# Probabilities as the stationary operand of the value products, and every causal mask of the transposed scores added by TensorE

**Profiler page.** How to read it: one execution, slowest core, us unless ns; L and a number is a source line. 1 busy time by engine, 2 the same in 40 slices (tenths; PEclk the granted TensorE clock), 3 DMA queues, 4 the chain that set the end, 5 groups by cost and what they waited for, 6 DMA issues and landing times.

```text
span 442.2 us, 10504 instructions
## 1 busy us (share of the span) xinstructions
PE 389.9 (88%) x3222; PEld 343.8 (78%) x3222; DVE 339.2 (77%) x862; ACT 173.1 (39%) x377; POOL 210.3 (48%) x376
## 2 busy tenths in 40 slices
PE   4362987999999999999999999999999999999870
PEld 4352786979798888979797979889897979797850
DVE  5568656788887978888888888797888886876564
ACT  6551334343434334343434343443434353435300
POOL 6265133433646454564646364545456464344314
PEclk9659799999999999999999999999999999999996
DMA  5297862929376784939393948777493939701000
GB/s 148 71 201 117 139 111 75 168 73 144 84 142 108 130 115 118 122 98 156 88 160 81 146 88 146 100 130 110 114 133 92 152 89 156 106 1 33 1 13 24
DMA packets 145828, 47.33 MB, mean 107 GB/s; under 512 B 104349, under 2 KB 142113, under 8 KB 145802
## 3 DMA queue, kind: packets, MB, share of 16 engines
q1 hardware_dynamic: 139898, 42.68, 59.9%
q10 hardware_dynamic: 5184, 2.36, 2.8%
q0 software_dynamic: 720, 1.97, 1.6%
HBM read 30.73 MB, written 14.68 MB: 103 GB/s over the span
## 4 chain that ended last, share of the span: by engine, by line
PE 77%; DVE 7%; issue 5%; SPq 3%; DMA 2%; ACT 2%; ACTq 2%; POOL 1%; DVEq 0%; POOLq 0%
PE ps_pv L967 35%; PE ps_ab L952 6%; PE ps_ab L941 6%; PE ps_m L886 5%; PE ps_m L885 5%; PE ps_m L887 5%; PE ps_ab L924 4%; DVE row_max L743 3%; PE ps_m L898 3%; PE ps_n L988 2%; DMA q_diag<-plain_parts 1%; PE ps_n L1038 1%; DVE inv_den L757 1%; ACTq L590 1%; ACT k_diag L511 1%
## 5 line engine op out<-in xcount | busy, mean ns | idle before, releaser
L967 PE MATMUL ps_pv<-probs,v_diag 128*128 128x192 f32 (+3 forms) x1024 | 187.1, 319 | 1.9 <-ACT probs L555 1.9
L555 ACT ACTIVATE probs<-ps_ab 128x512 f32<-128x512 f32 (+1 forms) x176 | 97.5, 559 | 166.8 <-PE ps_ab L941 160.5
L967 PEld LDWEIGHTS ps_pv<-probs,v_diag 128*128 128x128 f32 x1024 | 145.9, 191 | 7.8 <-ACT probs L555 2.8
L743 DVE TENSOR_REDUCE row_max<-ps_ab 128x2 f32<-128x512 f32 (+3 forms) x176 | 108.9, 632 | 16.0 <-PE ps_ab L952 15.6
L952 PE MATMUL ps_ab<-k_plain,q_diag 128*128 128x192 bf16 (+3 forms) x512 | 64.8, 240 | 0.0
L941 PE MATMUL ps_ab<-q_plain,k_diag 128*128 128x192 bf16 (+3 forms) x512 | 64.7, 234 | 0.0
L924 PE MATMUL ps_ab<-mask_a_bf,ident_bf 128*128 128x128 bf16 (+2 forms) x176 | 44.7, 254 | 20.4 <-DVE row_max L743 10.3
L448 POOL COPY v_diag<-v_rows 64x128 f32<-64x128 f32 x64 | 25.2, 394 | 66.3 <-PE ps_pv L967 44.0
L924 PEld LDWEIGHTS ps_ab<-mask_a_bf,ident_bf 128*128 128x128 bf16 x176 | 17.6, 100 | 33.1 <-DVE row_max L743 18.1
L722 DVE TENSOR_REDUCE y_sel<-ps_m 128x128 f32<-128x1024 f32 x30 | 36.6, 1219 | 7.6 <-PE ps_m L898 7.6
L952 PEld LDWEIGHTS ps_ab<-k_plain,q_diag 128*128 128x128 bf16 x512 | 36.9, 101 | 5.2 <-issue 0.3
(11 more groups left out here) (162 smaller groups left out, 737.1 us busy)
## 6 DMA issues: line engine op xcount, KB each, us to landing
plain_parts<-rot SPq DMA_DIRECT2D x180, 64.0 KB, 2.0
k_plain<-plain_parts SPq DMA_DIRECT2D x16, 384.0 KB, 3.8
q_diag<-plain_parts SPq DMA_DIRECT2D x32, 192.0 KB, 5.0
q_plain<-plain_parts SPq DMA_DIRECT2D x16, 384.0 KB, 6.1
k_diag<-plain_parts SPq DMA_DIRECT2D x32, 192.0 KB, 6.6
x_in<-in_L_attn_x_dram SPq DMA_DIRECT2D x16, 128.0 KB, 5.9
x_res<-in_L_attn_x_dram SPq DMA_DIRECT2D x16, 128.0 KB, 3.0
out_dram<-y_out POOLq DMA_DIRECT2D x15, 128.0 KB, 2.6
```

The costliest lines, as they stand in the source:

```text
L555: act.activation(probs[:, k % PR, 0:cols], ps_b[k % 2][:, 0:cols], ACT.Exp, scale=SCALE)\
L743: last = dve.tensor_reduce(row_max[:, NBLK - 1 - j, groups[0]:groups[-1] + 1], scores[:, :, col:col + width(j)], AX.X, ALU.max)
L967: mm = pe.matmul(ps_pv[:, g // 4, BLK * j:S], v_diag[q][:, j, 128 * g:128 * g + 128], probs[:, k % PR, col:col + width(j)], start=(j == 0 ...
```

**Timings so far.**

| engine | busy us | share of the span | instructions |
|---|---|---|---|
| PE (TensorE products) | 389.9 | 88% | 3222 |
| PEld (weight loads, which overlap PE) | 343.8 | 78% | 3222 |
| DVE (VectorE) | 339.2 | 77% | 862 |
| ACT (ScalarE) | 173.1 | 39% | 377 |
| POOL (GpSimd) | 210.3 | 48% | 376 |

**Computes.**

```python
q, k, v = (x @ w + b for w, b in ((wq, bq), (wk, bk), (wv, bv)))      # 16 heads of 8; rope on q and k
scores = jnp.einsum('bhqd,bhkd->bhqk', q, k) / jnp.sqrt(8.0) + causal  # -1e9 above the diagonal
attn = jax.nn.softmax(scores, axis=-1)
y = jnp.einsum('bhqk,bhkd->bhqd', attn, v).reshape(B, S, 128) @ wo + bo
x = layernorm(x + y)
# experts: argmax of softmax(x @ wg), the first 512 tokens of each expert are kept
x = layernorm(x + gate * (x @ W[e].T + b[e]))
```

**Change tried.** The operands of the value products change places. Each holds a 128 x 128 tile of float32 probabilities and moves 18 columns of values (8 features and a column of ones for each head of a pair) or 36, so that `ps_acc` has queries on partitions. The transposed scores are divided anew into 10 chunks of 512 columns, five for each half of the head pairs, and a step has 14 slots. Four value tiles stand in each slot, one behind each quarter of the slot's score and maxima products; in slots 9 and 12 they stand together. The mask is added by a product in all chunks of scores that need one; the cuts on VectorE are gone. ScalarE copies each half of the accumulator out, VectorE adds the two parts of the later query rows, and the normalised rows are transposed by TensorE ahead of the output projection.

```diff
-CHUNKS (11 of the transposed scores) ... CUT_LATE = [k for k, (blocks, _) in enumerate(CHUNKS) if blocks[0] >= 2]
+B_CHUNKS = [(kind, h) for h in range(2) for kind in ("first", "rest", "last_first", "third", "second")]
+NCH = len(B_CHUNKS)
 B_SLOT, PV_SLOT, SLOTS = 2, 4, NCH + 4
+MID_SLOT = PV_SLOT + NCH // 2
...
+def score_parts(chunk):                  # (key block, pair, first query, queries, column)
+    kind, h = chunk
+    if kind in ("first", "last_first"):
+        g = HALF * h + (0 if kind == "first" else 2)
+        return [(0, g, 0, S, 0), (0, g + 1, 0, S, S)]
+    if kind == "second":
+        return [(1, HALF * h + i, 128, 128, 128 * i) for i in range(HALF)]
+    if kind == "third":
+        return [(2, HALF * h + i, 128, 128, 128 * i) for i in range(HALF)]
+    return [part for i in range(HALF)
+            for part in ((3, HALF * h + i, 192, BLK, 128 * i), (1, HALF * h + i, 64, BLK, 128 * i + BLK))]
+MASK_PITCH = {"first": S, "last_first": S, "third": 128, "rest": BLK}
...
 # ScalarE: at slot 9 with h = 0, at the last slot with h = 1
+            def copy_half(c, h):
+                after(act, "pv_ready", c, NCH, NCH // 2 * (h + 1))
+                after(act, "normed", c)
+                cols = slice(HALF * GC * h, HALF * GC * h + HALF * GC)
+                for t in range(2):
+                    at = 64 - 64 * t
+                    act.activation(pv_rest[64:128, t, cols], ps_acc[at:at + 64, 2 + t, :, :].rearrange("p g c -> p (g c)"),
+                                   ACT.Copy)
+                act.activation(pv_main[:, :, cols], ps_acc[:, 0:2, :, :].rearrange("p a g c -> p a (g c)"), ACT.Copy)\
+                    .then_inc(s_["pv_copied"], 1)
...
+                    if slot == 3 and has(d):
+                        after(act, "at_ready", d, 1, 1)
+                        after(act, "y_ready", d)
+                        act.activation(attn_t[:, :], ps_n[:, 0:S], ACT.Copy).then_inc(s_["at_done"], 1)
...
 # VectorE: the cuts (ALU.min) and the reciprocals of 128 x 256 are gone
+                    if slot == 1 and has(d):
+                        after(dve, "pv_copied", d, 2, 2)
+                        dve.tensor_tensor(pv_main[64:128, :, :], pv_main[64:128, :, :], pv_rest[64:128, :, :], ALU.add)\
+                            .then_inc(s_["joined"], 1)
...
+                        dve.reciprocal(inv_den[:, :], heads[:, :, HD]).then_inc(s_["den_done"], 1)
...
 # TensorE
+            def value_waits(c, k):
+                after(pe, "exp_done", c, NCH, k + 1)
+                if k == 0:
+                    after(pe, "v_done", c, 1, 1)
+                if k % (NCH // 2) == 0:
+                    after(pe, "pv_copied", c, 2, k // (NCH // 2))
+            def value_tile(k, i, q):
+                kind, h = B_CHUNKS[k]
+                v = v_diag[q][:, :, :, :, :].rearrange("p j g h c -> p j g (h c)")
+                if kind in ("first", "last_first"):
+                    gi = (0 if kind == "first" else 2) + i // 2
+                    to, moving = ps_acc[:, i % 2, gi, :], v[:, 0, HALF * h + gi, :]
+                elif kind == "rest":
+                    to, moving = ps_acc[:, 2:4, i, :], v[:, 1:4:2, HALF * h + i, :]
+                else:
+                    to, moving = ps_acc[:, 1, i, :], v[:, 1 if kind == "second" else 2, HALF * h + i, :]
+                mm = pe.matmul(to, probs[:, k % PR, 128 * i:128 * i + 128], moving,
+                               start=(k % (NCH // 2) == 0 and i == 0), stop=True, skip_group_check=True)
...
+                    for i in range(4):
+                        if scores:
+                            score_piece(c, k, i, q)          # mask at i = 0, then a quarter of the products
+                        for nth, (t, km) in enumerate(maxima):
+                            maxima_piece(t, km, i, p if t is b else q, nth, len(maxima), is_step(t, 0))
+                        if values and not apart:
+                            if i == 0:
+                                value_waits(c, kv)
+                            value_tile(kv, i, q)
...
-                    if slot == 4 and has(d):
+                    if slot == 3 and has(d):
                         after(pe, "normed", d, 1, 1)
...
+                            mm = pe.transpose(ps_n[:, 128 * t:128 * t + 128], attn[:, t, :], C("ident"))
+                        mm.then_inc(s_["at_ready"], 1)
+                    if slot == 5 and has(d):
+                        after(pe, "at_done", d, 1, 1)
...
+                            mm = pe.matmul(ps_n[:, 128 * t:128 * t + 128], attn_t[:, 128 * t:128 * t + 128], wo_in[:, :],
```

More of the change, by code:

```diff
@@ L43 @@
 SCALE = float(1.0 / np.sqrt(np.float32(HD)))
-V_PITCH = 128 + PH * HD
-V_ROW = PAIRS * V_PITCH
+VC = HD + 1
+GC = PH * VC
+HALF = PAIRS // 2
 CHUNKS = [((0,), (2 * h, 2 * h + 1)) for h in range(4)]
@@ L53 @@
 CHUNKS += [((1,), (2 * h, 2 * h + 1)) for h in range(4)]
-CUT_LATE = [k for k, (blocks, _) in enumerate(CHUNKS) if blocks[0] >= 2]
-NCH = len(CHUNKS)
+NMAX = len(CHUNKS)
+B_CHUNKS = [(kind, h) for h in range(2) for kind in ("first", "rest", "last_first", "third", "second")]
+NCH = len(B_CHUNKS)
 B_SLOT, PV_SLOT, SLOTS = 2, 4, NCH + 4
+MID_SLOT = PV_SLOT + NCH // 2
 EARLY = 2
@@ L62, in _layout @@
     at = 0
-    for name, w in (("ident", 128), ("before", 128), ("cos", S), ("sin", S), ("mask_a", BLK), ("mask_b", BLK), ("keep_b", BLK),
+    for name, w in (("ident", 128), ("before", 128), ("cos", S), ("sin", S), ("mask_a", BLK), ("mask_b", BLK),
                     ("stacked", BLK), ("head_cols", PH * HD), ("head_is", PH), ("tie", E), ("max_sel", H // 2)):
@@ L156, in layer_kernel @@
         max_rows = sb("max_rows", [2 * MAX_ROWS, S], bf)
-        v_diag = [sb(f"v_diag{p}", [128, NBLK, V_ROW]) for p in range(2)]
+        v_diag = [sb(f"v_diag{p}", [128, NBLK, PAIRS, PH, VC]) for p in range(2)]
         k_diag = [sb(f"k_diag{p}", [128, PAIRS, NBLK, PH, BLK], bf) for p in range(2)]
         q_plain = [sb(f"q_plain{p}", [128, PAIRS, S], bf) for p in range(2)]
-        weighted, sums = sb("weighted", [128, S]), sb("sums", [128, S])
-        inv_den = sb("inv_den", [128, S])
-        attn = sb("attn", [128, S])
+        pv_main, pv_rest = sb("pv_main", [128, 2, PAIRS * GC]), sb("pv_rest", [128, 2, PAIRS * GC])
+        inv_den = sb("inv_den", [128, 2 * H])
+        attn, attn_t = sb("attn", [128, 2, 128]), sb("attn_t", [128, S])
         x_res, x_bias = sb("x_res", [128, 2, 128]), sb("x_bias", [128, 2, 128])
@@ L182, in layer_kernel @@
         ps_a, ps_b = [ps_ab[:, i, :] for i in range(2)], [ps_ab[:, i, :] for i in range(2, 4)]
-        ps_pv = pb("ps_pv", [128, 2, S])
+        ps_pv = pb("ps_pv", [128, 512])
+        ps_acc = ps_pv[:, 0:4 * HALF * GC].rearrange("p (a g c) -> p a g c", a=4, g=HALF)
         ps_m = pb("ps_m", [128, 2, 512])
@@ L202, in layer_kernel @@
         names += """a_ready a_taken widened parted ex_ready maxrows_done v_ready vrows_done v_done""".split()
-        names += """b_ready exp_done cut_done pv_ready""".split()
-        names += """pv_copied sums_copied den_done normed xb_done y_ready z1_done st1_done mv1_done ve1_done
+        names += """b_ready exp_done pv_ready""".split()
+        names += """pv_copied joined den_done normed at_ready at_done xb_done y_ready z1_done st1_done mv1_done ve1_done
                     rs1_done x1_done""".split()
@@ L445, in step @@
                         for hl in range(PH):
-                            dst = v_diag[p][BLK * hl:BLK * hl + BLK, jj:NBLK:2, :].rearrange("p t (g c) -> p t g c", c=V_PITCH)
+                            dst = v_diag[p][BLK * hl:BLK * hl + BLK, jj:NBLK:2, :, hl, 0:HD]
                             src = v_rows[BLK * jj:BLK * jj + BLK, :, :].rearrange("p t (g c) -> p t g c", g=PAIRS)
-                            last = pool.tensor_copy(dst[:, :, :, HD * hl:HD * hl + HD], src[:, :, :, HD * hl:HD * hl + HD])
+                            last = pool.tensor_copy(dst, src[:, :, :, HD * hl:HD * hl + HD])
                     last.then_inc(s_["v_done"], 1)
                     after(pool, "v_done", b, 1, 1)
-                    after(pool, "a_taken", b, NCH, NCH)
+                    after(pool, "a_taken", b, NMAX, NMAX)
                     after(pool, "ex_ready", b)
@@ L548, in step @@
                     k = slot - B_SLOT
+                    if slot == MID_SLOT and has(c):
+                        copy_half(c, 0)
+                    if slot == 3 and has(d):
+                        after(act, "at_ready", d, 1, 1)
+                        after(act, "y_ready", d)
+                        act.activation(attn_t[:, :], ps_n[:, 0:S], ACT.Copy).then_inc(s_["at_done"], 1)
                     if has(c) and 0 <= k < NCH:
-                        cols = columns_of(CHUNKS[k])
                         after(act, "b_ready", c, NCH, k + 1)
                         after(act, "pv_ready", c, NCH, k + 1 - PR)
```

(95 more changed lines are left out.)

12 lines of the change are left out of this document (4 added, 8 removed).

**Predicted.** TensorE was taken to bound the kernel's middle. Per sequence, 0.9 us saved by load pace, less 0.4 for masks and 0.2 for transposes, plus 0.8 hidden, waits cancelling: 15 us in all, so 430 us, range 416 to 447.

**Outcome.** Change in run time: +1.8%.

The changed kernel took 456.23 us, the median of five runs (450.19 to 458.55), against 445.54 us (445.01 to 446.93): 1.0183 times the time before, with a 95% interval of 1.0099 to 1.0267. The profiled execution took 450.19 us.

What follows compares the result with a forecast made beforehand.

Steps and rivals of the forecast that it cites:

- 80 value instructions paced by the weight load save 0.9 us a sequence: Value products on TensorE: 40 tiles of two instructions, each paced by its load, take 8.8 us a sequence against 9.7.
- Masks cost 0.4 us more, two transposes 0.2: TensorE, per sequence: masks on 1,024 more score columns cost 0.4 us, two float32 transposes of the attention rows 0.2 us.
- Tiles behind score or maxima products hide 0.8 us a sequence of weight loads: TensorE: about 24 value tiles a sequence load weights while the product ahead moves, each hiding 0.02 to 0.08 us.
- Half of the 10.3 us that TensorE waited for row maxima comes back, 5 us, and new waits take as much: Less VectorE work saves 5 us of waits; the mid-step accumulator copy and GpSimd's maxima chain take it back.
- Faster, 430 us: Whole kernel: 0.9 to 1.1 us saved a sequence, 15 us over 16 sequences; chance of faster 0.74.
- some 450 us, if interleaving hides nothing and new waits cost 0.6 us a sequence: Strongest slower case: accumulator copies, an extra hop through ScalarE and shorter slots expose 0.6 us; chance of slower 0.21.

**Why the prediction was wrong.**

**The main cause.** The change lost its gain, and 6 to 11 us more, for the most part to TensorE's clock in the drain of the pipeline, the stretch in which no new sequence enters. There the granted clock fell to 0.50 (1.2 GHz) for 23.8 us of 107.3, where the kernel before ran at 1.00 (2.4 GHz) to its last product and needed 97.2 us. The busy time of each engine in the two drains, before and after (from:to and length in us; PE, PEld, DVE, ACT, POOL; mean granted clock; share and GB/s of the DMAs):

```profile
345.02:442.20 97.18, 80.30 (x632) 69.40 (x630) 67.42 (x194) 31.00 (x72) 39.78 (x80) 0.96 0.40 60
...
341.24:448.50 107.26, 88.00 (x711) 76.85 (x710) 59.80 (x183) 31.75 (x81) 38.97 (x80) 0.86 0.32 53
```

Of the 10.1 us between them 7.7 are more time of TensorE at work (80.30 to 88.00 us), though this kernel's full steps had become shorter, and 2.4 are more time in which it is idle (16.9 to 19.3 us). So new waits have a part, but the smaller one.

The table takes the profiled executions from the products with the gate weights in the last full step (at 341 to 346 us) to the end; the time at clock 0.50 is counted up to the last product. In the last column half of that time is taken off, which is the most that the clock can have cost; added work is still in it.

| kernel | drain us | of it at clock 0.50 | added work us (estimate) | drain less half of the time at 0.50 |
|---|---|---|---|---|
| before | 97.2 | 0 | 0 | 97.2 |
| changed | 107.3 | 23.8 | 0 | 95.4 |
| changed, another execution | 113.3 | 37.4 | 0 | 94.6 |
| changed, four value tiles together behind the scores and maxima of a slot | 106.9 | 23.9 | 0 | 95.0 |
| changed, 40 products of 512 columns added | 106.6 | 10.2 | 8.6 | 101.5 |
| changed, 40 products of 18 columns added | 118.1 | 37.4 | 8.8 | 99.4 |
| changed, 50 products of 512 columns added | 109.2 | 13.6 | 10.8 | 102.4 |
| before, the same 50 added | 106.4 | 3.5 | 10.8 | 104.7 |

With this most taken off, the drain of the changed kernel is some 2 us shorter than that of the kernel before, without added work (95.4 and 97.2) and with the 50 products in both (102.4 and 104.7). The added work is worked out from the products' starts, 0.215 us from one of 512 columns to the next and 0.11 us for each of the two instructions of one of 18.

What TensorE did between the waits made the difference: with 40 products of 512 columns added to the two steps that make the transposed scores of the last two sequences, the clock stayed at 1.00 through both and the kernel took 450.4 us, and with as many of 18 columns, which took nearly the same time, it fell twice there and the kernel took 460.5 us. Idle time alone does not account for the falls: the kernel before kept 1.00 past 4.0 us in which TensorE was busy for 2.1, and the clock fell after 4.0 us with 3.6 busy where products of 18 columns had been added. In full steps the projections and experts, with 256 and 512 columns moved at a time, stand between the value tiles, and the clock stays at 1.00 in both kernels. The 40 products differ in more than their columns (bf16 queries against a float32 identity), and the kernel before kept 1.00 with float32 value products of 64 to 256 columns. So it is shown that the clock fell, and that other products at the same places held it. That it fell for the few columns is the likely reading, not taken apart from the rest.

The drain is not the only place. While the pipeline filled, between 63 and 75 us, the six profiles of the changed kernel and its variants had 3.4 to 10.2 us at 0.50, and the two of the kernel before, with and without added products, had none. Half of that, 1.7 to 5.1 us, is the most that it can have cost; what it did cost was not measured.

Step by step, as the prediction had it. The table gives the us of a full step that TensorE spent from the start of each product to the start of the next, with waits in a line of their own (mean of six steps). The middle column is the changed kernel with the four value tiles of a slot together behind its scores and maxima, in place of one behind each quarter of them.

| part | before | value tiles together | changed |
|---|---|---|---|
| value products | 9.42 | 8.44 | 7.75 |
| transposed scores | 2.45 | 2.46 | 2.71 |
| row maxima | 2.21 | 2.29 | 2.32 |
| masks of the transposed scores, by products | 0.47 | 0.88 | 0.88 |
| transposes of the attention rows | 0 | 0.27 | 0.27 |
| output projection | 0.44 | 0.53 | 0.53 |
| all else | 8.40 | 8.30 | 8.33 |
| waits | 0.62 | 0.73 | 0.92 |
| step | 24.02 | 23.91 | 23.71 |

- *80 value instructions paced by the weight load save 0.9 us a sequence.* Right in full steps: 9.42 to 8.44 with the tiles together, 0.98. The step that failed is that it counted this pace for all 16 sequences. In the half-clock stretches of the drain one score product with its value tile took 0.45 us in place of 0.25, and the drain grew by 10.1 us. The prediction had no term for the clock, though the change replaced products that moved 64 to 256 columns with products that move 18 or 36.
- *Masks cost 0.4 us more, two transposes 0.2.* Right: 0.41 and 0.27.
- *Tiles behind score or maxima products hide 0.8 us a sequence of weight loads.* Mis-sized, and put down without a row of the trace that shows it: the tiles did become 0.69 us cheaper, but the scores behind them dearer by 0.25, the maxima by 0.03 and the waits by 0.19, so that the step gained 0.20 (23.91 to 23.71).
- *Half of the 10.3 us that TensorE waited for row maxima comes back, 5 us, and new waits take as much.* Mis-sized at both ends: all of the wait for row maxima is gone from TensorE's products, and another wait, as long as that was, took its place, one that the prediction did not name. In the changed kernel the transposes of the attention rows wait for the product with the inverse sums on VectorE, behind a chain of sum, reciprocal and product that the accumulator's copies start (us in total, times, longest us):

```profile
PE ps_n L1051 <- DVE attn L785: 10.5, 14, 0.9
```

  The waits of a full step grew from 0.62 to 0.92 us.
- *Faster, 430 us; or some 450 us, if interleaving hides nothing and new waits cost 0.6 us a sequence.* The full step gained 0.31 us and not 0.9 to 1.1, which makes the changed kernel 3.8 us ahead by the last of them and not 15. The slower side came about, but not by its mechanism: the full steps were faster, and the loss came in the drain, with half-clock stretches of 24 and 37 us in the two profiles and 2.4 us of more idle time in the first. That the time came out near these 450 us is luck.

In the trace before, products of 64 columns start 0.110 us apart with float32 weights and 0.030 us apart with bf16 ones, and float32 products of 16 columns, those with the gate weights, start 0.11 us apart as well: the float32 load paces them, and not the columns. The Trainium skill, "TensorE: Matmul & The Clock Gate", section "Weight-path perf modes — Fast Weight Load (FWL) and DoubleRow", has a fast weight load that float32 does not get. The trace agrees with it.

**What to carry to other kernels.**

When a product is turned round so that it loads much and moves little, its time at full clock is only half the estimate: look at the stretches where little else runs, in the fill and in the drain, and ask what will still hold the granted clock there. That the records show an engine as busy is no proof; compare the granted clock stretch by stretch, as this kernel won 4 us up to its last full step and lost 10 behind it. And a load that is hidden behind a neighbour's product is a gain only in so far as the neighbour and the waits do not grow: of 0.69 us won on the value tiles in a step, 0.20 remained.

**What the runs showed of the hardware that was not expected.**

- The granted clock fell to 0.50 with TensorE busy for 3.63 of the 4.00 us before, where 40 products of 18 columns had been added to the changed kernel, and held at 1.00 past 4.00 us with 2.10 busy, in the kernel before.
- The same program's drain spent 23.8 us at half clock in one execution and 37.4 in another, and the second drain was 6 us longer. The runs of this kernel spread over 8 us, those of the kernel before over 2 to 4.
- Work that is thrown away can cost nothing: with 40 added products of 512 columns, some 8.6 us of work, the changed kernel took 450.36 us (448.94 to 454.56) and without them 455.75 us (450.96 to 458.63) on the same chip, where 50 such products, some 10.8 us, made the kernel before 8.5 us slower (445.90 to 454.40).
